# Attention with a routed FFN: an own order of work for the second head pair, and earlier loads of its experts' weights

### What is the reference?

```python
def _L0_attn_ref(x, W_Q, W_K, W_V, W_O):
    q = jnp.einsum('ahe,bce->bach', W_Q, x)
    k = jnp.einsum('ahe,bce->bach', W_K, x)
    v = jnp.einsum('ahe,bce->bach', W_V, x)
    scores = jnp.einsum('bach,baCh->bacC', k, q)
    masked = jnp.where(causal, scores, jnp.float32(-MASK_VAL))
    attn = jax.nn.softmax(masked / np.float32(np.sqrt(D_HEAD)), axis=-1)
    z = jnp.einsum('bacC,baCh->bach', attn, v)
    return jnp.einsum('aeh,bach->bce', W_O, z)

def _L0_ffn_ref(x, gate_w, gate_b, w1, b1, w2, b2):      # E = 64, K = 3, C = 64, H = 512
    top_l, top_i = jax.lax.top_k(xf @ gate_w + gate_b, K)
    gates = jax.nn.softmax(top_l, axis=-1)
    ...
    buf = jnp.zeros((E, C, D), x.dtype).at[fe, pos].set(xf[tok], mode='drop')
    h = jax.nn.gelu(jnp.einsum('ecd,edh->ech', buf, w1) + b1[:, None, :], approximate=False)
    y = jnp.einsum('ech,ehd->ecd', h, w2) + b2[:, None, :]
    rows = y[fe, jnp.minimum(pos, C - 1)] * (fg * valid.astype(x.dtype))[:, None]
    return jnp.zeros_like(xf).at[tok].add(rows)

xn = _layernorm(x, axis=-1)
x = x + _L0_attn_ref(xn, ...) * _silu(_L0_ffn_ref(xn, ...))
```

### Which lines change?

The second iteration gets a table of its own. In the old table, cut to what the second iteration does of it, `tok` 0 stands at step 8, `tok` 1 at 9, `up` 0 at 14, `tok` 2 and `up` 1 at 19, `tok` 3 and `up` 2 at 25, `up` 3 at 28, `tok` 4 at 29 and `up` 4 at 30. In the new one `tok` and `up` stand at steps 18 to 30, and all else of this iteration at the steps of before. The first-layer weights and biases of three expert pairs, and the second-layer weights of five, are loaded in the first iteration, behind the stacking of the second sequence, once the slots are zeroed and VectorE has written the last routing table. The tokens of three pairs are loaded in the second iteration behind the stacking of the second sequence.

```diff
+SECOND = {
+    1: [("rsum", 1, 1)], 2: [("pv", 1, 1)], 4: [("out", 1, 1)], 5: [("q", 1, 0), ("q", 1, 1)],
+    11: [("k", 1, 0), ("k", 1, 1)], 13: [("v", 1, 0)], 14: [("rsum", 0, 0)], 15: [("pv", 0, 0)],
+    16: [("out", 0, 0), ("v", 1, 1)], 17: [("rsum", 0, 1)], 18: [("tok", 0)], 19: [("tok", 1), ("up", 0)],
+    20: [("tok", 2), ("up", 1)], 21: [("q", 0, 0), ("q", 0, 1)], 22: [("up", 2)], 23: [("k", 0, 0), ("pv", 0, 1)],
+    25: [("tok", 3), ("out", 0, 1)], 26: [("rsum", 1, 0), ("k", 0, 1)], 27: [("pv", 1, 0)], 28: [("up", 3)],
+    29: [("tok", 4), ("v", 0, 0)], 30: [("up", 4)], 31: [("out", 1, 0), ("v", 0, 1)],
+}
...
-        return {"second": use[0] not in ("hidT", "down"), "end": left}.get(kind, True)
-
-    table = {"first": FIRST, "last": FINAL}.get(kind, MIDDLE)
+        return left if kind == "end" else True
+
+    table = {"first": FIRST, "second": SECOND, "last": FINAL}.get(kind, MIDDLE)
...
+            def load_tok(pair, e):
+                sp.dma_start(tok[:, e % 3, :], slots[bass.ds(pair * P, P), :]).then_inc(ffn_in[e], 16)
+
             def load_up(pair, e):
-
-                sp.dma_start(tok[:, e % 3, :], slots[bass.ds(pair * P, P), :]).then_inc(ffn_in[e], 16)
+                load_tok(pair, e)
+                load_first_layer(pair, e)
+
+            def load_first_layer(pair, e):
                 sp.dma_start(w1_sb[:, e % 3, :, :],
                              w1[bass.ds(pair * 2, 2), :, :].rearrange("e d h -> d e h")).then_inc(ffn_in[e], 16)
...
-                if kind == "second":
-
-                    sp.wait_ge(scattered, 16 * TILES * K)
-                    load_up(0, 0)
-                    load_up(1, 1)
-                if own:
+                if kind == "mid":
                     load_up(first_pair + 2, 2)
...
                 stack(1)
+                if kind == "first":
+                    sp.wait_ge(zero_filled, 64)
+                    sp.wait_ge(routing_read, 1)
+                    for e in range(3):
+                        load_first_layer(e, e)
+                    for e in range(MID_FFN):
+                        load_down(e, e)
+                if kind == "second":
+                    sp.wait_ge(scattered, 16 * TILES * K)
+                    for e in range(3):
+                        load_tok(e, e)
...
-                for e in range(MID_FFN):
-                    results_out(e)
+                if kind == "mid":
+                    for e in range(MID_FFN):
+                        results_out(e)
...
-                    link(dve.scalar_tensor_tensor(out=from_slot[:, :].rearrange("p (t k) -> p t k", k=K),
-                                                  in0=expert[:, :, :, 0], scalar=float(CAP), in1=place[:, :, :],
-                                                  op0=ALU.mult, op1=ALU.add))
+                    dve.scalar_tensor_tensor(out=from_slot[:, :].rearrange("p (t k) -> p t k", k=K),
+                                             in0=expert[:, :, :, 0], scalar=float(CAP), in1=place[:, :, :],
+                                             op0=ALU.mult, op1=ALU.add).then_inc(routing_read, 1)
```

More of the change, by code:

```diff
@@ L274, in build @@
         routed = sem("routed")
+        routing_read = sem("routing_read")
         zero_set = sem("zero_set")
@@ L421, in body @@
                     load_heads(p + 1)
-                if kind == "second":
-                    sp.wait_ge(scattered, 16 * TILES * K)
-                    load_up(0, 0)
-                    load_up(1, 1)
-                if own:
+                if kind == "mid":
                     load_up(first_pair + 2, 2)
                 def results_out(e):
[L432 to L435, removed]
+                    sp.wait_ge(*down_done[e])
+                    store_y(first_pair - MID_FFN + e, e)
+                    if kind == "mid" or e < LAST_FFN:
                         load_down(first_pair + e, e)
```

### Where does the old version spend its time?

The page is one execution under the profiler, slowest core; times in us unless marked ns, Lnnn a source line. Parts: engine busy times, 40 slices in busy tenths (PEclk is TensorE's granted clock), DMA queues, the critical chain, the costliest instruction groups (busy, mean ns, idle before and its releaser), DMA issues.

```text
span 696.7 us, 15188 instructions
## 1 busy us (share of the span) xinstructions
PE 630.2 (90%) x4888; PEld 407.9 (59%) x4888; DVE 443.5 (64%) x834; ACT 435.8 (63%) x1032; POOL 100.1 (14%) x113
## 2 busy tenths in 40 slices
PE   3688998299999999999999999999999999998980
PEld 1555565155667756666667756666667756575540
DVE  7589574165756758475756758475756758466783
ACT  3365664256587656866587656866587756877540
POOL 2001777200000000000000000000000000017773
PEclk9699999589999999999999999999999999999995
DMA  3604140545650577145750477145750477126223
GB/s 98 205 1 99 38 119 16 149 102 172 169 177 18 129 217 212 60 115 149 191 174 18 125 231 197 57 121 145 191 172 21 124 230 189 45 82 180 52 54 83
DMA packets 66068, 85.82 MB, mean 123 GB/s; under 512 B 10280, under 2 KB 31164, under 8 KB 66032
## 3 DMA queue, kind: packets, MB, share of 16 engines
q1 hardware_dynamic: 62960, 80.84, 42.3%
q0 software_dynamic: 3072, 4.52, 2.6%
HBM read 53.54 MB, written 8.39 MB: 89 GB/s over the span
## 4 chain that ended last, share of the span: by engine, by line
PE 69%; POOL 12%; DVE 8%; issue 6%; DMA 2%; ACT 2%; POOLq 1%; SPq 0%; DVEq 0%; ACTq 0%
PE ps_t L612 14%; PE ps_m L661 14%; PE ps_s L597 8%; PE ps_s L598 7%; POOL slots_dram L521 6%; PE ps_m L680 5%; PE ps_m L693 5%; PE ps_m L554 4%; POOL w_sb L530 4%; PE ps_m L669 3%; PE ps_m L686 3%; PE ps_m L558 2%; POOL b_sb L530 2%; DVE row_min L1026 2%; PE ps_s L600 2%
## 5 line engine op out<-in xcount | busy, mean ns | idle before, releaser
L766 ACT ACTIVATE probs<-ps_s,row_min 128x128 f32<-128x128 f32 (+7 forms) x256 | 190.0, 742 | 221.0 <-DVE row_min L1026 218.7
L1026 DVE TENSOR_REDUCE row_min<-ps_s 128x1 f32<-128x128 f32 (+7 forms) x256 | 190.9, 754 | 58.8 <-PE ps_s L600 55.4
L612 PE MATMUL ps_t<-ident,probs 128*128 128x128 f32 x1152 | 177.9, 279 | 8.6 <-DVE probsT L1041 5.7
L612 PEld LDWEIGHTS ps_t<-ident,probs 128*128 128x128 f32 x1152 | 124.5, 142 | 32.0 <-issue 8.8
L597 PE MATMUL ps_s<-q_hl,k_hh 128*128 128x512 f16 (+3 forms) x384 | 127.7, 333 | 13.0 <-ACT probs L766 8.7
L661 PE MATMUL ps_m<-probsT,v_sb 128*64 128x512 f32 (+3 forms) x768 | 130.9, 490 | 0.3 <-ACT probsT L785 0.3
L598 PE MATMUL ps_s<-q_hl,k_ll 128*128 128x512 f16 (+3 forms) x384 | 121.8, 330 | 0.0
L785 ACT ACTIVATE probsT<-ps_t 128x128 f32<-128x128 f32 (+3 forms) x256 | 110.8, 433 | 2.6 <-PE ps_t L612 1.8
L530 POOL DMA_INDIRECT w_sb<-results_dram,from_slot x36 | 36.2, 1004 | 507.6 <-DMA results_dram<-y_sb 496.9
L661 PEld LDWEIGHTS ps_m<-probsT,v_sb 128*64 128x64 f32 x768 | 52.8, 137 | 77.6 <-issue 68.1
L1041 DVE COPY probsT<-ps_t 128x512 f32<-128x512 f32 x128 | 87.4, 683 | 6.2 <-PE ps_t L612 6.0
(11 more groups left out here) (94 smaller groups left out, 585.2 us busy)
## 6 DMA issues: line engine op xcount, KB each, us to landing
w_sb<-w_in SPq DMA_DIRECT2D x32, 512.0 KB, 3.7
w_sb<-w_in SPq DMA_DIRECT2D x64, 256.0 KB, 2.9
q_hl<-parts SPq DMA_DIRECT2D x64, 128.0 KB
k_hh<-parts SPq DMA_DIRECT2D x64, 128.0 KB
k_ll<-parts SPq DMA_DIRECT2D x64, 128.0 KB
b_sb<-b_in SPq DMA_DIRECT2D x64, 128.0 KB, 3.7
slots_dram<-w_sb SPq DMA_DIRECT2D x4, 512.0 KB, 4.1
tok<-slots_dram SPq DMA_DIRECT2D x32, 64.0 KB, 2.0
```

Of the source, the lines that this page charges most:

```text
L612: last = pe.transpose(ps_t[n % 2][:, P * (j % GRP):P * (j % GRP) + P], probs[:, t % SLOTS, P * j:P * j + P], ident[:, :])
L766: act.activation(probs[:, t % SLOTS, 0:n], ps_s[t % 2][:, 0:n], ACT.Exp, bias=row_min[:, t % 4:t % 4 + 1], scale=-1.0, accum_out=row_sum[: ...
L1026: dve.tensor_reduce(row_min[:, t % 4:t % 4 + 1], ps_s[t % 2][:, 0:P * (i + 1)], AX_X, ALU.min).then_inc(min_ready, 1)
```

### How fast was the old version?

| what | before |
|---|---|
| median of three runs | 698.06 us |
| span of the profiled execution | 696.7 us |
| TensorE (PE) busy | 630.2 us, 90% |
| ScalarE (ACT) busy | 435.8 us, 63% |
| VectorE (DVE) busy | 443.5 us, 64% |
| GpSimd (POOL) busy | 100.1 us, 14% |
| the 48 scatters (L521): first and last start | 66.4 and 126.6 us |
| DMA queue of SyncE | 80.84 MB, 42.3% of 16 engines |

### What did the forecast say?

TensorE was taken to bound the kernel nearly everywhere except where the change acts. Removing 13.2 us of standstill and 3.6 us of low clock gives 16.8 us, less 1.5: net 15.3 us, 682.8 us, 679 to 687 in 8 of 10 cases.

### What happened to the run time?

The kernel now needs 1.8% less time.

The changed kernel takes 685.27 us (median of 4 runs, 685.08 to 685.96) against 697.79 us for the kernel before on the same chip: a ratio of 0.982, 95% interval 0.9807 to 0.9834, 12.5 us less.

A forecast was written before the change was run, and what follows sets the result against it.

The forecast's parts named there:

- The standstill, 13.2 us: Second iteration, before the first two token blocks: TensorE waits of 11.98 and 1.17 us would be removed, 13.2 us together.
- The low clock after it, 3.6 us: From 135 to 145 us: work at granted clock 0.50, then 0.67 on average, would run faster, saving some 3.6 us.
- the pace of softmax in the wide steps 8 to 16, 1.5 us given back: Second iteration: steps 8 to 16 lose their filling and softmax sets the pace there, so 1.5 us is taken off.
- Two transposes and one up product move to the later half: Second iteration: these move to the later half but are the same work; no time was taken off for the move.
- The early loads cost nothing: First iteration: 4.1 MB of added loads at 253 GB/s take 16 us, cost little and should not lengthen it.
- The feared case: First-iteration loads crowd scatter and stacking copies; scores some 20 us late, tokens after step 18: about 705 us; slower, chance 0.03.

### Why was the prediction right, and one step of it wrong?

The main cause of the measured 12.5 us is that TensorE no longer stands behind the scatter. In the kernel before it met the first token transpose at step 8 of the second iteration, waited 11.98 us for it and 1.17 us for the next, and everything behind it in its program order waited too. With the scatter cut to half and nothing else changed, the kernel before lost both waits and took 683.37 us, 15.2 us less than the 698.60 us measured beside it. The early weights are the smaller part: with them alone and the old order, 8.74 us of the wait stayed and the kernel took 692.43 us, 6.2 us less than before; with the new order alone and the weights late, it took 687.84 us, 10.8 us less.

**The standstill, 13.2 us: right.** Both waits are gone after the change.

**The low clock after it, 3.6 us, and the pace of softmax in the wide steps 8 to 16, 1.5 us given back: right in size, with a wrong reason for the 1.5 us.** The kernel with half the scatter, which has the old order and no stall, takes 20.63 us for steps 8 to 16 in place of 35.86. By the windows of the profile TensorE was busy for 21.35 of the 35.86 us, at a mean granted clock of 0.71, and for 17.87 of the 20.63 us, at 1.00: 3.48 us less with 128 matmuls in both. It was idle for 14.51 and 2.76 us, 11.75 us less; the two waits are 13.15 us, so 1.40 us came back. The prediction put this down to filling that is lost, the small FFN uses between the wide steps, and in this run the filling was still there. What TensorE waits for there is the copying of the transposed probabilities out of PSUM, 0.94 us for ScalarE and 1.60 us for VectorE, with the filling and without it.

**Two transposes and one up product move to the later half, "but they are the same work": this step failed.** The move was taken as costing nothing. With half the scatter, the new order took 60.88 us from step 8 to step 32 and the old one 59.29 us: 1.59 us more. In steps 8 to 16 the move takes 1.03 us of work away and saves only 0.51 us, as TensorE waits there for softmax and the copies. In steps 16 to 32, where it is nearly always busy, the work costs its full 1.38 us, and TensorE stands idle for another 0.72 us: 2.10 us. The largest of the new waits stands at a move of the same table that the prediction did not price: the up product of the third expert pair goes from step 25 to 22 and waits there 0.62 us for VectorE to empty a PSUM bank. A transpose at step 26 waits 0.46 us for ScalarE, where the old order has one wait of 0.31 us. Whether the 0.72 us would go with that product left at step 25 was not run. The changed kernel shows the same 40.77 us in its later half and two waits at the same places, 0.62 and 0.47 us. The 1.59 us are the larger part of the 15.3 - 12.5 = 2.8 us that did not come; the time still fell into the stated range of 679 to 687 us because the range was wide enough for it.

**What is left, about 1.2 us, stays open.** In the profiled execution of the changed kernel the granted clock fell to half (1.2 GHz) from about 134 to 137 us, after a stretch in which TensorE was busy for 3.31 of 5 us, and steps 8 to 16 took 1.0 to 1.3 us longer than in the three other runs with the new order, where the clock stayed at 2.4 GHz. That would close the sum. But the changed kernel with its weights loaded late, which has the same TensorE work up to step 16, kept the full clock in its own profiled execution. And filling the idle time with 64 unused matmuls held the clock there and left the median at 685.55 us; in its profiled execution the clock was lower at 20 to 40 us, where nothing had been changed (0.67 and 0.50 against 1.00 and 0.66), and the second iteration began 0.79 us later. How often the clock falls in the timed runs is not shown. On the clock after idle time the trace of before has 0.50 at the end of the 12 us of standing still, and 1.00 again from 145 us on. The Trainium skill says, in "TensorE: Matmul & The Clock Gate" (Part 1), that "the default state is throttled, and activity releases the throttle". The trace agrees with it.

**The early loads cost nothing: right, as far as it can be seen, though they were more than was said.** From 65 to 83 us the DMA share rose from 0.11 to 0.91 and the rate from 38 to 294 GB/s; TensorE's busy time there went from 16.29 to 16.41 us. The last scatter started at 126.30 us in place of 126.62, and the stacking of the next sequence at 93.60 in place of 93.80. The second iteration began at 104.23 us, and at 102.68 and 105.02 us in two other executions with the same early loads; in the four without them it began at 104.02 to 104.84 us. A cost of some tenths of a microsecond would not stand out from this. The prediction counted 4.1 MB. From 60 to 90 us the rate rose from 56 to 231 GB/s, which is 5.25 MB: the weights are 4.2 MB by their shapes, and the biases, copied to 64 partitions each, another 1.1 MB. The feared case, loads that crowd the first iteration and delay the tokens past step 18, did not come: the first token transpose waited for nothing. The loads were worth more than the prediction said, which gave them no term of their own: with the weights loaded late the new order takes 2.57 us longer, and TensorE then waits 2.06 and 0.53 us for weights and tokens that come together.

### What carries over to other kernels?

An engine that runs in program order pays for an early, small use of late data with everything that stands behind it; look at what the first such use waits for, and move it behind the landing. Then price the work that moves, at the place it leaves and at the place it moves to: where TensorE waited for other engines, 1.03 us less work saved only 0.51 us, and where it was nearly always busy, 1.38 us more work cost all of it and 0.72 us of new waits besides. A load can often be taken off a critical queue by issuing its independent part into an earlier stretch with a low DMA share.

### What did the runs show of the hardware that was not expected?

- The chain of scatters did not feel 294 GB/s beside it: 48 starts from 66.0 to 126.3 us after the change, 66.4 to 126.6 us before, 1.28 us apart in both ((126.3 - 66.0) / 47).
- The DMA queues moved 327 GB/s in 70 to 80 us at a share of 1.02, above the 261 and 253 GB/s at 130 to 135 and 135 to 140 us in the kernel before, of which the prediction had taken 253 as the rate.
- The load that waits for the last scatter is issued 1.2 us after the end of that scatter's record: 128.78 us against 126.62 + 0.97 = 127.59 us before, and 127.64 against 125.51 + 0.97 = 126.48 us with the early weights and the old order. The Trainium skill says of DMAs issued from GpSimd, in "Perfetto Trace Analysis" (DMA Instruction — SWDGE (GPSIMD)), that the profiler's end is the end of descriptor generation and not of the data's movement. The 1.2 us fit this; how much of them is data movement no run here shows.
- Executions with the same TensorE work in a stretch (130 to 135 us, 3.30 to 3.31 of 5 us busy) were granted different clocks: 0.89 in the changed kernel, and 1.00 with the weights late and in both runs with half the scatter.
